# Residual graph layer: the last 256 rows end in two portions of 128, with another normalization for each

## The edit

Feature half 1 of ROWS_B is run as ROWS_C (rows 256 to 383, PSUM buffer 0) and then ROWS_D (rows 384 to 511, PSUM buffer 1), each over the 8 node tiles with matmuls of 128 columns. Each portion gets its own z, projection, addition and bn_stats. For row tiles 2 and 3 bn_aggr gives mean and variance, ScalarE takes the root of the variance with epsilon as bias, and VectorE does reciprocal and Newton steps for one row tile after the other in pairs. ScalarE normalizes row tile 2 and stores it, VectorE normalizes row tile 3, and SyncE's queue stores it.

```diff
--- before.py
+++ after.py
@@ -29,6 +29,7 @@
 STORED_AT = STORE_AT + PARTS
 XT_AT = 10
 ROWS_A, ROWS_B = slice(0, COLS // 2), slice(COLS // 2, COLS)
+ROWS_C, ROWS_D = slice(COLS // 2, COLS // 2 + P), slice(COLS // 2 + P, COLS)
 WARM = 7
 
 
@@ -84,6 +85,15 @@
         half_vrr = sb("half_vrr", [P, ROW_TILES])
         rstd = sb("rstd", [P, ROW_TILES])
         shift = sb("shift", [P, ROW_TILES])
...
 
         y_ps = [ctx.enter_context(nc.psum_tensor(f"y_ps{b}", [P, HALVES, COLS], F32)) for b in range(2)]
         proj_ps = [ctx.enter_context(nc.psum_tensor(f"proj_ps{r}", [P, COLS], F32)) for r in range(ROW_TILES)]
@@ -130,7 +140,17 @@
         norm_made = sem("norm_made")
         stored = sem("stored")
         last_norm_made = sem("last_norm_made")
-        last_stored = [sem(f"last_stored{n}") for n in range(2)]
+        last_stored = [sem(f"last_stored{n}") for n in range(3)]
...
 
         out_v = out.rearrange("(p i) f -> p (i f)", i=TILES)
 
@@ -179,6 +199,10 @@
                                          weight.rearrange("(h p) f -> p h f", p=P)).then_inc(w_landed, 16)
 
             chunks(sp, load)
+
+            sp.wait_ge(end_norm_made, 1)
+            sp.dma_start(out_v[:, (TILES - 1) * C:TILES * C], normed[:, 3 * C:4 * C]).then_inc(last_stored[2], 16)
+            sp.wait_ge(last_stored[2], 16)
 
         @block.scalar
         def _(act):
@@ -237,16 +261,26 @@
             chunks(act, split)
 
 
+            root(CHUNKS - 1, slice(0, 2))
+            act.wait_ge(shift_made, CHUNKS)
+            nc.scalar.activation(normed[:, C:2 * C], summed[:, 1, :], ACT.Identity,
+                                 bias=shift[:, 1:2], scale=rstd[:, 1:2]).then_inc(norm_made, 1)
+            act.wait_ge(norm_made, (CHUNKS - 1) * ROW_TILES + 1)
+            act.wait_ge(last_norm_made, 1)
+            act.dma_start(out_v[:, (TILES - 4) * C:(TILES - 2) * C],
+                          normed[:, 0:2 * C]).then_inc(last_stored[0], 16)
+
+            act.wait_ge(eps_made, 1)
             for n in range(2):
-                root(CHUNKS - 1 + n, slice(2 * n, 2 * n + 2))
-                act.wait_ge(shift_made, CHUNKS + n)
-                r = 2 * n + 1
-                nc.scalar.activation(normed[:, r * C:(r + 1) * C], summed[:, r, :], ACT.Identity,
-                                     bias=shift[:, r:r + 1], scale=rstd[:, r:r + 1]).then_inc(norm_made, 1)
-                act.wait_ge(norm_made, (CHUNKS - 1) * ROW_TILES + n + 1)
-                act.wait_ge(last_norm_made, n + 1)
-                act.dma_start(out_v[:, (TILES - 4 + 2 * n) * C:(TILES - 2 + 2 * n) * C],
-                              normed[:, 2 * n * C:(2 * n + 2) * C]).then_inc(last_stored[n], 16)
+                act.wait_ge(end_mean_made, n + 1)
+                nc.scalar.activation(end_std[:, n:n + 1], end_mv[:, n, 1:2], ACT.Sqrt,
+                                     bias=eps_col[:, 0:1]).then_inc(end_std_made, 1)
+            act.wait_ge(end_shift_made, 1)
+            nc.scalar.activation(normed[:, 2 * C:3 * C], summed[:, 2, :], ACT.Identity,
+                                 bias=end_shift[:, 0:1], scale=end_rstd[:, 0:1]).then_inc(norm_made, 1)
+            act.wait_ge(norm_made, (CHUNKS - 1) * ROW_TILES + 2)
+            act.dma_start(out_v[:, (TILES - 2) * C:(TILES - 1) * C],
+                          normed[:, 2 * C:3 * C]).then_inc(last_stored[1], 16)
             for n in range(2):
                 act.wait_ge(last_stored[n], 16)
 
@@ -349,6 +383,7 @@
                         scale_and_shift(q - 1, q - 1)
 
             nc.vector.memset(idle[:, :], 0.0).then_inc(idle_made, 1)
+            nc.vector.memset(eps_col[:, :], EPS).then_inc(eps_made, 1)
             dve.wait_ge(first_x_landed, 16)
             nc.vector.tensor_copy(x_hi[:, 0, :], x_raw[:, 0, :]).then_inc(first_x_hi_made, 1)
             dve.wait_ge(first_x_hi_made, 1)
@@ -387,10 +422,58 @@
             last_z(ROWS_B, slice(0, 1), 0, 2)
             scale_and_shift(CHUNKS - 1, CHUNKS - 1, slice(0, 2))
             last_norm(CHUNKS - 1)
-            last_z(ROWS_B, slice(1, 2), 0, 3)
-            sums(CHUNKS - 1, slice(2, 4))
-            scale_and_shift(CHUNKS - 1, CHUNKS, slice(2, 4))
-            last_norm(CHUNKS)
+            last_z(ROWS_C, slice(1, 2), 0, 3)
+
+
+            def end_sum(r):
+                dve.wait_ge(projected, (CHUNKS - 1) * ROW_TILES + r + 1)
+                nc.vector.tensor_tensor(summed[:, r, :], proj_ps[r][:, 0:C], x_raw[:, TILES - ROW_TILES + r, :],
+                                        ALU.add).then_inc(sum_made, 1)
+
+            def end_stats(r):
+                dve.wait_ge(sum_made, (CHUNKS - 1) * ROW_TILES + r + 1)
+                nc.vector.bn_stats(stats[:, r, :], summed[:, r, :]).then_inc(stats_made, 1)
+
+            def end_mean(r, n):
+                dve.wait_ge(stats_made, (CHUNKS - 1) * ROW_TILES + r + 1)
+                nc.vector.bn_aggr(end_mv[:, n, :], stats[:, r, :]).then_inc(end_mean_made, 1)
+
+            end_sum(2)
+            last_z(ROWS_D, slice(1, 2), 1, 4)
+            end_stats(2)
+            end_sum(3)
+            end_mean(2, 0)
+            end_stats(3)
+            end_mean(3, 1)
+
+            for n in range(2):
+                dve.wait_ge(end_mean_made, n + 1)
+                nc.vector.tensor_scalar(end_var[:, n:n + 1], end_mv[:, n, 1:2], EPS, None,
+                                        ALU.add).then_inc(end_var_made, 1)
+            for n in range(2):
+                dve.wait_ge(end_std_made, n + 1)
+                nc.vector.reciprocal(end_rough[:, n:n + 1], end_std[:, n:n + 1]).then_inc(end_rough_made, 1)
+
+            for n in range(2):
+                dve.wait_ge(end_rough_made, n + 1)
+                dve.wait_ge(end_var_made, n + 1)
+                nc.vector.scalar_tensor_tensor(out=end_vrr[:, n:n + 1], in0=end_rough[:, n:n + 1],
+                                               scalar=end_var[:, n:n + 1], in1=end_rough[:, n:n + 1],
+                                               op0=ALU.mult, op1=ALU.mult).then_inc(end_vrr_made, 1)
+            for n in range(2):
+                dve.wait_ge(end_vrr_made, n + 1)
+                nc.vector.tensor_scalar(end_half[:, n:n + 1], end_vrr[:, n:n + 1], -0.5, 1.5, ALU.mult,
+                                        ALU.add).then_inc(end_half_made, 1)
+            for n in range(2):
+                dve.wait_ge(end_half_made, n + 1)
+                nc.vector.tensor_tensor(end_rstd[:, n:n + 1], end_half[:, n:n + 1], end_rough[:, n:n + 1],
+                                        ALU.mult).then_inc(end_rstd_made, 1)
+            dve.wait_ge(end_rstd_made, 1)
+            nc.vector.scalar_tensor_tensor(out=end_shift[:, 0:1], in0=end_mv[:, 0, 0:1], scalar=-1.0,
+                                           in1=end_rstd[:, 0:1], op0=ALU.mult, op1=ALU.mult).then_inc(end_shift_made, 1)
+            dve.wait_ge(end_rstd_made, 2)
+            nc.vector.tensor_scalar(normed[:, 3 * C:4 * C], summed[:, 3, :], end_mv[:, 1, 0:1], end_rstd[:, 1:2],
+                                    ALU.subtract, ALU.mult).then_inc(end_norm_made, 1)
 
         @block.tensor
         def _(pe):
@@ -485,19 +568,26 @@
             last.then_inc(last_y_made, 1)
 
             pe.wait_ge(z_made, (CHUNKS - 1) * HALVES)
-            for h in range(HALVES):
-                for n, (k, j) in enumerate(last_tiles):
-                    last = tile_half(0, k, j, h, ROWS_B, first_tile=TILES - len(last_tiles))
-                    if n == len(last_tiles) // 2 - 1:
-                        if h == 0:
-
-                            pe.wait_ge(sum_made, (CHUNKS - 1) * ROW_TILES)
-                            project_last([0, 1], 0, 1)
-                            project_last([0, 1], 1, 1)
-                        else:
-                            project_last([2, 3], 0, 2)
-                last.then_inc(last_y_made, 1)
-            project_last([2, 3], 1, 3)
+            for n, (k, j) in enumerate(last_tiles):
+                last = tile_half(0, k, j, 0, ROWS_B, first_tile=TILES - len(last_tiles))
+                if n == len(last_tiles) // 2 - 1:
+
+                    pe.wait_ge(sum_made, (CHUNKS - 1) * ROW_TILES)
+                    project_last([0, 1], 0, 1)
+                    project_last([0, 1], 1, 1)
+            last.then_inc(last_y_made, 1)
+            for k, j in last_tiles:
+                last = tile_half(0, k, j, 1, ROWS_C, first_tile=TILES - len(last_tiles))
+            last.then_inc(last_y_made, 1)
+            project_last([2, 3], 0, 2)
+
+            pe.wait_ge(xt_scaled, CHUNKS + 1)
+            for n, (k, j) in enumerate(last_tiles):
+                last = tile_half(1, k, j, 1, ROWS_D, first_tile=TILES - len(last_tiles))
+                if n == len(last_tiles) // 2 - 1:
+                    project_last([2], 1, 3)
+            last.then_inc(last_y_made, 1)
+            project_last([3], 1, 4)
 
 
 def kernel(x, adj, L0_gnn_t, L0_gnn_weight):
```

(21 more changed lines are left out.)

## The computation

```python
support = x @ weight                                  # x: 4096 x 256, weight: 256 x 256
h = x + (1.0 - t) * support + t * (adj @ support)     # adj: 4096 x 4096, float32
m = mean(h, axis=-1); v = var(h, axis=-1)
out = (h - m) / sqrt(v + 1e-5)
```

## The kernel as it stood

| | before |
|---|---|
| median of 3 runs | 388.89 us |
| profiled execution, first to last instruction | 386.6 us |
| PE busy | 376.5 us (97%) |
| DVE busy | 229.0 us (59%) |
| ACT busy | 178.8 us (46%) |
| from the last z (378.71) to the issue of the last store (384.12) | 5.41 us |
| VectorE, addition of one row tile (mean) | 0.42 us |
| PEld, one weight load (mean) | 190 ns |
| mean granted TensorE clock | 0.996 of full speed |
| share of PE in the chain that ended last | 96% |

### Its profile

The page is one execution under the profiler, slowest core; times in us unless marked ns, Lnnn a source line. Parts: engine busy times, 40 slices in busy tenths (PEclk is TensorE's granted clock), DMA queues, the critical chain, the costliest instruction groups (busy, mean ns, idle before and its releaser), DMA issues.

```text
span 386.6 us, 5115 instructions
## 1 busy us (share of the span) xinstructions
PE 376.5 (97%) x1775; PEld 314.7 (81%) x1775; DVE 229.0 (59%) x346; ACT 178.8 (46%) x206; POOL 0.2 (0%) x4
## 2 busy tenths in 40 slices
PE   6999999999999999999999999999999999999992
PEld 3888888888888888888888888888888888888892
DVE  3969577545665448654585536754477544665544
ACT  5858555443544445533346354454354443544301
POOL 0000000000000000000000000000000000000000
PEclk9999999999999999999999999999999999999998
DMA  7999965757547665466764766565755757551001
GB/s 264 408 394 404 410 213 163 250 189 263 168 154 239 205 239 186 172 214 195 240 198 166 225 227 216 163 203 192 255 164 163 243 194 266 162 161 67 2 0 54
DMA packets 23901, 80.13 MB, mean 207 GB/s; under 512 B 2768, under 2 KB 3280, under 8 KB 23888
## 3 DMA queue, kind: packets, MB, share of 16 engines
q1 hardware_dynamic: 22448, 75.64, 57.8%
q10 hardware_dynamic: 1440, 4.33, 2.9%
HBM read 75.76 MB, written 4.19 MB: 207 GB/s over the span
## 4 chain that ended last, share of the span: by engine, by line
PE 96%; DMA 1%; DVE 1%; ACT 0%; SPq 0%; issue 0%
PE y_ps L439 79%; PE y_ps L427 11%; PE proj_ps L412 5%; DMA adj_raw<-adj_cols 1%; PE proj_ps L475 1%; ACT adj_hi L217 0%; DVE summed L281 0%; DVE stats L286 0%; ACT normed L244 0%; DVE z L365 0%; SPq L163 0%; SPq L159 0%; SPq L158 0%; SPq L153 0%; ACT std L194 0%
## 5 line engine op out<-in xcount | busy, mean ns | idle before, releaser
L330 DVE TENSOR_TENSOR adj_lo<-adj_raw,adj_hi 128x1024 fp32r<-128x1024 f32 (+1 forms) x128 | 156.0, 1221 | 136.9 <-ACT adj_hi L217 135.7
L217 ACT ACTIVATE adj_hi<-adj_raw 128x1024 fp32r<-128x1024 f32 (+1 forms) x128 | 135.2, 1056 | 139.6 <-PE y_ps L439 120.9
L439 PE MATMUL y_ps<-adj_hi,x_hi 128*128 128x512 f32 (+1 forms) x464 | 177.6, 383 | 0.0
L439 PE MATMUL y_ps<-adj_lo,x_hi 128*128 128x512 f32 (+1 forms) x464 | 177.2, 382 | 0.0
L439 PE MATMUL y_ps<-adj_hi,x_lo 128*128 128x512 f32 (+1 forms) x464 | 177.1, 382 | 0.0
L439 PEld LDWEIGHTS y_ps<-adj_hi,x_lo 128*128 128x128 f32 x464 | 87.2, 188 | 17.0
L439 PEld LDWEIGHTS y_ps<-adj_hi,x_hi 128*128 128x128 f32 x464 | 87.3, 188 | 16.7
L439 PEld LDWEIGHTS y_ps<-adj_lo,x_hi 128*128 128x128 f32 x464 | 87.3, 188 | 16.6
L194 ACT ACTIVATE std<-var_eps 128x4 f32<-128x4 f32 (+1 forms) x9 | 1.8, 205 | 43.5 <-DVE var_eps L302 43.5
L427 PE MATMUL y_ps<-adj_hi,x_hi 128*128 128x512 f32 x64 | 17.4, 392 | 2.1 <-ACT adj_hi L217 1.3
L427 PE MATMUL y_ps<-adj_hi,x_lo 128*128 128x512 f32 x64 | 17.3, 389 | 0.0
(11 more groups left out here) (41 smaller groups left out, 121.5 us busy)
## 6 DMA issues: line engine op xcount, KB each, us to landing
adj_raw<-adj_cols SPq DMA_DIRECT2D x127, 512.0 KB, 4.1
xt_sb<-x_cols SPq DMA_DIRECT2D x8, 512.0 KB, 4.9
x_raw<-x_rows SPq DMA_DIRECT2D x15, 256.0 KB, 11.6
out<-normed ACTq DMA_DIRECT2D x7, 512.0 KB, 4.1
adj_raw<-adj_cols SPq DMA_DIRECT2D x2, 256.0 KB, 3.7
out<-normed ACTq DMA_DIRECT2D x2, 256.0 KB, 2.0
w_raw<-weight SPq DMA_DIRECT2D x1, 256.0 KB, 12.0
x_raw<-x_rows ACTq DMA_DIRECT2D x1, 128.0 KB, 3.9
```

Source lines behind the costliest of these rows:

```text
L217: nc.scalar.activation(adj_hi[:, k % PARTS, lead * COLS:], adj_raw[:, k % RAW, lead * COLS:], ACT.Copy).then_inc(adj_hi_made, 1)
L330: nc.vector.tensor_tensor(adj_lo[:, k % PARTS, lead * COLS:], adj_raw[:, k % RAW, lead * COLS:], adj_hi[:, k % PARTS, lead * COLS:].bitcas ...
L439: last = nc.tensor.matmul(y_ps[b][:, h, rows], xp[:, tile, feats], ap[:, k % PARTS, cols], start=(tile == first_tile and i == 0), stop=(ti ...
```

## Expected

The prediction took TensorE to bound the kernel, with short VectorE and ScalarE operations counting only behind its last matmul. Matmuls +2.4, tail -1.4 and store hand-over +0.2 us gave 390.1 us, range 388.0 to 395.2.

## Measured

The edit cost 0.93% of the run time.

The changed kernel takes 392.36 us (median of 6 runs, 391.94 to 393.9), the kernel before 388.82 us (6 runs): ratio 1.0093, 95% interval 1.0078 to 1.0108. It is 3.5 us slower. The profiled execution's span went from 386.6 to 390.1 us, by the same 3.5 us.

A forecast was written before the change was run, and what follows sets the result against it.

The forecast's parts named there:

- Pace of the short matmuls: Second half-feature pass: 48 matmuls of 128 columns at 0.105 to 0.12 us each, 5.3 us in all, 2.4 more.
- The two rivals about the pace: Second half-feature pass: a matmul of 128 columns takes 0.066 us if loads hide, or 0.213 us at four times per column.
- its way to a faster kernel: Second half-feature pass: loads hide, pace 0.066 us, 0.3 us more matmuls against 1.4 saved, 387.8 us; faster by over 0.2%: 0.16.
- its way to 394.8 us: Second half-feature pass: 128 columns take four times as long each, pass 10.2 us; nearly the weight of the likeliest case.
- the likeliest case: Whole kernel: 2.4 us more matmuls, 1.4 saved in the tail, 0.2 for the store's hand-over, 390.1 us.
- one projection: Tail behind the last matmul: one projection remains there, for the single row tile left; no saving or cost was priced.
- The shorter tail: Behind the last matmul: one row tile's work remains and bn_aggr replaces five operations; 1.4 us saved.
- the hand-over of the last store to another queue: End of the kernel: moving the last store to another queue costs 0.2 us.
- the first big term: Second half-feature pass: 48 matmuls of 128 columns instead of 24 of 256, 2.4 us more.
- the gain: Tail behind the last matmul: 1.4 us saved.

## Afterwards

### Why the prediction was right on the side, and what its sum missed

**The main cause.** The forecast was 390.1 us, slower, in a range of 388.0 to 395.2; the time was 392.36 us, 3.5 us slower than before. Two costs of about 2 us each, with a smaller third, outweigh a gain of 1.25 us. The first is the matmuls: with only the second half-feature pass cut into 48 matmuls of 128 columns, and everything else as before, the kernel took 391.4 us against 388.4, and its trace has 2.4 us more up to the last z. The second is the store given to SyncE: with it back on ScalarE the changed kernel took 390.06 us instead of 392.36, and its span was 1.9 us shorter. The smaller third is a projection that now stands in the stream of matmuls, about 0.45 us. The second was all but absent from the prediction. The measured time is 2.3 us above the forecast and still inside the range, but that is luck: the range reached up to 395.2 us for matmuls at a quarter of the pace, which did not occur, and not for the costs that were missed.

**Pace of the short matmuls: right.** The prediction put a matmul of 128 columns at 0.105 to 0.12 us, from the 0.105 us between a weight load and the first matmul behind an idle engine, and expected hardly any gain over the 0.12 us of 256 columns. Measured: 0.108 to 0.111 us. The number is right, its working only in part: in the stream a load starts 0.05 us after the matmul ahead and its own matmul 0.06 us after the load (378.61, 378.66 and 378.72), so not 0.105 us lie between a load and its matmul, but 0.11 us between one load and the next. Each of these matmuls loads its own 128 x 128 weights, loads start 0.11 us apart, and with 64 columns the pace at the full clock is still 0.11. So 24 more matmuls cost 24 x 0.109 = 2.6 us less the 24 x 0.01 by which each of the others became shorter, 2.4 as forecast.
The Trainium skill, page "TensorE: Matmul & The Clock Gate", section "LDWEIGHTS (loading the stationary operand)", gives a load's time in ns as its columns divided by 1.2, an estimate of 107 ns for 128. The trace agrees with it in the step from one load to the next, 0.108 to 0.111 us, while the record of a single load lasts 0.19 us. The section "Back-to-back issue gap" of the same page of the Trainium skill gives about 81 ns for sustained matmuls of 128 columns; here the measured 0.11 us decides.

**The two rivals about the pace: both out.** The prediction's way to a faster kernel had the loads hidden and a pace of 0.066 us; its way to 394.8 us had each of the 128 columns take four times as long, as in the plain float32 projections, 0.213 us. Neither pace occurs at the full clock. The second had been given nearly as much weight as the likeliest case; no run bore it out.

**The projection moved into the pass: missed.** The prediction took "one projection" as staying at the end and counted no change on TensorE beside the pass. But the projection of row tile 2 now stands in the stream between matmuls (0.48 us in the chain), whereas before, the second of the last two projections ran under VectorE's first addition and cost nothing. Pass and projections together grew by 2.9 us, not by 2.4.

**The shorter tail: right in size within 0.15 us.** Forecast 1.4 us saved; measured 5.38 us before and 4.13 after, 1.25 saved. By pieces: z of 128 columns 0.36 for 0.49; one addition and one bn_stats less, 0.42 and 0.3, against 0.09 for the other row tile's bn_aggr, which stands between them; from the end of the statistics (381.52, now 383.73) to the normalization (383.49, now 385.22) 1.97 us became 1.49, since one bn_aggr (0.21 us up to the root) replaces the five operations that built the variance (0.73). The size is partly luck. The gains that the prediction prices, 0.42, 0.33 and 0.7, add up to 1.45 us; it names no price for bn_aggr and no gain for z, and the 0.1 us that it sets for each doubled step (root, reciprocal and three Newton operations) would take 0.5 back. From the root to the normalization the doubled steps took 1.25 us for 1.22, so the doubling cost next to nothing.

**The hand-over of the store: the step that failed.** The prediction allowed 0.2 us for "the hand-over of the last store to another queue". It cost 1.8 us of span behind the arithmetic (4.3 us to the end where it had been 2.5), and with the store put back on ScalarE the measured time fell by 2.3 us. It is not the queue: the store lands 1.8 us after its issue on either. In the kernel before, SyncE had issued its loads and reached its end (the record DRAIN, the last of an engine before the common end) at 349.5 us, 4.0 us after its last issue and with 29 us of matmuls still to run; that way to the end was hidden. With a store as its last act SyncE takes that way after the kernel's last store: branch at 387.37, an instruction transfer at 388.29, its DRAIN at 389.87, while ScalarE was through at 387.94. With SyncE's wait for the landing moved to ScalarE, SyncE's DRAIN came at 389.06, still 1.2 us behind ScalarE's, so the time goes with SyncE's end and not with the store's landing.
The trace shows the transfer inside the gap. In all six traces of this case an instruction transfer of 8 KB starts 1.5 to 1.7 us before SyncE's DRAIN (347.92 before 349.46 in the kernel before, 388.29 before 389.87 in the changed one, 387.40 before 389.06 with the wait moved). That the transfer is what holds SyncE was not tried by itself. The Trainium skill, page "Runtime: NRT & Kernel Launch", section "Instruction fetch mechanics", says that a taken branch to a target outside the loaded pages has to wait for a DMA fetch. The trace of the changed kernel agrees in that a transfer stands between branch and DRAIN where the step takes 2.5 us, and none where ScalarE takes 0.17 us.

**The sum with measured terms:** 0.1 us later start, +2.4 matmuls, +0.45 projection, -1.25 tail, +1.8 end = +3.5 us. The forecast's +1.2 had the first big term and the gain, and lacked the last 1.6 and the projection.

### What to carry to other kernels

Before splitting a last pass into smaller portions, compare the pace of its matmuls with the step from one weight load to the next: here a matmul with its own 128 x 128 load never ran faster than one per 0.11 us, at 128 and at 64 columns, where one of 256 columns took 0.12. So at 256 columns a matmul could become hardly any shorter, and the cut to 128 columns added 2.4 us of the 2.6 that its 24 additional matmuls take. Before giving the last operation to another engine, look at when that engine finished before the change and how long it took from its last work to its end; the step is not in the lines of the profile page, and whatever of it outlasts the other engines is added to the kernel: 1.9 us behind ScalarE here, and 1.2 with the wait moved. Ask also what the cut moves onto the busy engine: a projection that was hidden behind another engine is not hidden when it is put into the stream.

### What the runs showed of the hardware that was not expected

- SyncE's way from its last work to its DRAIN took 2.5 us behind its branch (4.0 us behind its last issue in the kernel before, 3.5 us with the wait moved away), against 0.17 us from branch to DRAIN on ScalarE. An instruction transfer of 8 KB started 1.5 to 1.7 us before that DRAIN in each of the six traces of this case.
- Matmuls of 64 columns, back to back with no idle time, were followed by a drop of the granted clock from 1.00 to 0.50 after 5.4 us, and the pace went from 0.11 to 0.21 us. The matmuls of 128 columns ran in stretches of 2.7 us at most, with plain float32 projections between, and there the clock stayed at 1.00 to the last matmul; whether the columns or the longer stretch made the difference was not tried. A finer cut can thus cost more than its count of matmuls: 14.8 us in the one run, in place of the 7.8 expected.
